# Softmax denominators of two pairs of heads in one chain of VectorE instructions, with new engine orders

## Chip, cores and metric

The kernel runs on the 8 cores of one Trainium2 chip. Each core works on 2 of the 16 batch elements and none of them exchanges data with another. The metric is the device time in microseconds (us) of the slowest core; differences are judged against 2%. Names used below: PE is TensorE, DVE is VectorE, ACT is ScalarE, POOL is GpSimd, SP is SyncE.

## Reference

Cross-attention with a gate, then a feed-forward layer with a top-1 choice among 8 LoRA experts, both with residuals, all in float32.

```python
x = x + tanh(g_xattn) * xattn(layernorm(x), ctx, mask)     # x, ctx: 16 x 256 x 256
x = x + tanh(g_ffn) * ffn(layernorm(x))

def xattn(x, context, mask):                # 16 heads of 64
    q = x @ Wq; k, v = split(context @ Wkv)
    sim = clip(where(mask, q k^T * 64 ** -0.5, -max), -5, 5)
    return (softmax(sim) @ v) @ Wo + bo

def ffn(x):                                 # D = 256, F = 1024, 8 experts of rank 4
    top1 = argmax(softmax(x @ gate_W.T + gate_b))
    base = x @ wi_W.T + wi_b
    inter = relu(base + (x @ lora_A[top1].T) @ lora_B[top1].T)
    return inter @ wo_W.T + wo_b
```

## The kernel before

Each core runs five instruction queues (PE, ACT, DVE, POOL, and SP for the loads and stores). The order on each queue is a hand-over list of units, written as a string: TENSOR_ORDER, SCALAR_ORDER, VECTOR_ORDER, GPSIMD_ORDER and SYNC_ORDER. An entry "k 1.2" is unit k of batch element 1 with index 2. An engine works strictly in its list's order; semaphores tie the lists together.

Precision: every operand of a matmul is split into a rounded high part and a low remainder (names _hi and _lo), and three products (hi hi, lo hi, hi lo) are summed. For most units ACT makes the high part out of PSUM or of a loaded weight buffer (entries "hi:" for weights), and DVE or POOL subtracts to make the remainder (entries "lo:" for weights). So the entry "q 0.1" stands in TENSOR_ORDER for the matmuls, in SCALAR_ORDER for the high part and in VECTOR_ORDER for the remainder. A remainder of DVE also frees the PSUM bank (two g_ps banks in turn serve all units but scores and apply).

Attention works on pairs of heads, 8 pairs per batch element, p = 0 to 7; two pairs make a group g, 4 per batch element. A pair goes through: scores (PE, into s_ps), clip (DVE, L920, by bound, which the entry bounds makes from the mask, L911), probs (ACT: two exponentials, L537 and L538; POOL: the low remainder, L498, or DVE for half of a pair named in VECTOR_ORDER), apply (PE, L668, into one of two o_ps banks; the value operand has columns of ones, so that the same matmuls give the denominators), den (ACT: L544 and L545 copy the denominators into a quarter of o_raw), norm (DVE: inverts the denominators and multiplies), o (ACT and POOL: high and low part of two pairs, oT). Apply p+2 waits until norm has read the o_ps bank of p (semaphore o_normed). Clip p+2 waits for apply p.

In norm the denominators lie along the free dimension of one row per block, all 32 rows of it alike. A transposing instruction turns blocks of 32 x 32 (L825), the reciprocal works on every 32nd column only (L827), and a second transposing instruction spreads the result back (L829). Two products follow (L832 and L833).

After all 8 pairs: wo (projection), x2 and its statistics, x2T (transposition on PE), gate and choose (expert, DVE), downT, up and add_lora, y, store. The feed-forward of batch element 0 lies among the attention of element 1. The entries fill are matmuls on a constant at the start, where PE has no work yet.

## Time and profile before

| what | value |
|---|---|
| time, median of 3 runs | 133.84 us (133.01 to 142.21) |
| profiled execution | 134.72 us, span of its slowest core (6) 132.9 us |
| spans of the 8 cores | 129.9 to 132.9 us |
| PE busy | 122.7 us (92%), 1002 matmul records |
| DVE busy | 96.2 us (72%) |
| ACT busy | 84.2 us (63%) |
| POOL busy | 81.5 us (61%) |
| granted PE clock of core 6 | 1.000 of full speed over the span |

The span is the time from a core's first to its last instruction; the time of an execution holds what lies around it as well. Busy shares are shares of the span of core 6. Ends of matmuls are modelled, so a busy PE can hide short waits; where a wait matters, its starts are compared.

### The profile page before, as it was taken

What the parts mean: (1) busy time and instruction counts of PE and PEld (TensorE: products, weight loads), DVE (VectorE), ACT (ScalarE), POOL (GpSimd) and SP (SyncE); (2) the same over time, 40 slices, a digit from 0 to 9 for tenths busy, and PEclk for the clock granted to TensorE, in tenths of its full rate; (3) what the DMA queues carried; (4) which work ended last, traced back from release to release, by engine and by line L of the source; (5) the groups of instructions that cost most, each with busy time, mean ns of one, the idle gap of its engine ahead of it and who ended that gap; (6) DMA issues with size and microseconds to landing.
All of it is one profiled execution on the core that took longest, in us unless ns stands there. A gap on an engine that the chain in (4) does not pass through costs nothing.

```text
span 132.9 us, 2671 instructions; the slowest of 8 cores (129.9 to 132.9 us)
## 1 busy us (share of the span) xinstructions
PE 122.7 (92%) x1002; PEld 113.9 (86%) x1002; DVE 96.2 (72%) x207; ACT 84.2 (63%) x132; POOL 81.5 (61%) x67
## 2 busy tenths in 40 slices
...
DMA packets 4332, 9.39 MB, mean 71 GB/s; under 512 B 608, under 2 KB 1120, under 8 KB 4320
## 3 DMA queue, kind: packets, MB, share of 16 engines
...
q14 instruction: 4, 0.03, 0.1%
HBM read 8.70 MB, written 0.52 MB: 69 GB/s over the span
## 4 chain that ended last, share of the span: by engine, by line
PE 48%; DVE 17%; POOL 11%; DMA 8%; ACT 6%; issue 6%; SPq 2%; DVEq 0%; POOLq 0%
PE o_ps L668 10%; DMA w_buf<-in_Wv 8%; PE g_ps L786 7%; PE g_ps L685 5%; POOL probs_lo_part L498 5%; PE s_ps L647 5%; PE s_ps L729 4%; PE g_ps L714 4%; PE s_ps L766 4%; PE g_ps L700 4%; DVE exp_s L920 3%; POOL oT_lo L474 2%; DVE bound L911 2%; POOL wi_lo L468 2%; ACT probs_hi_part L537 2%
## 5 line engine op out<-in xcount | busy, mean ns | idle before, releaser
L498 POOL TENSOR_TENSOR probs_lo_part<-exp_s,probs_hi_part 128x1024 fp32r<-128x1024 f32 x16 | 39.3, 2456 | 10.9 <-ACT exp_s L538 10.8
L920 DVE SCALAR_TENSOR_TENSOR exp_s<-s_ps,bound 128x1024 f32<-128x1024 f32 x16 | 19.5, 1217 | 2.2 <-PE s_ps L647 1.6
L537 ACT ACTIVATE probs_hi_part<-exp_s 128x1024 fp32r<-128x1024 f32 x16 | 16.9, 1056 | 1.0 <-DVE exp_s L920 0.9
L538 ACT ACTIVATE exp_s<-exp_s 128x1024 f32<-128x1024 f32 x16 | 16.7, 1045 | 0.0
L474 POOL TENSOR_TENSOR oT_lo<-o_raw,oT_hi 128x512 fp32r<-128x512 f32 x8 | 10.5, 1309 | 3.7 <-ACT oT_hi L522 3.7
L668 PE MATMUL o_ps<-probs_hi_part,v_hi 128*128 128x256 f32 x64 | 10.7, 289 | 0.2 <-issue 0.2
L668 PE MATMUL o_ps<-probs_lo_part,v_hi 128*128 128x256 f32 x64 | 10.7, 289 | 0.1
L668 PE MATMUL o_ps<-probs_hi_part,v_lo 128*128 128x256 f32 x64 | 10.2, 282 | 0.0
L668 PEld LDWEIGHTS o_ps<-probs_hi_part,v_hi 128*128 128x128 f32 x64 | 8.7, 188 | 1.0 <-issue 0.4
L668 PEld LDWEIGHTS o_ps<-probs_lo_part,v_hi 128*128 128x128 f32 x64 | 8.7, 191 | 0.8 <-POOL probs_lo_part L498 0.7
L522 ACT ACTIVATE oT_hi<-o_raw 128x512 fp32r<-128x512 f32 x8 | 5.0, 629 | 6.3 <-DVE o_raw L833 5.3
L668 PEld LDWEIGHTS o_ps<-probs_hi_part,v_lo 128*128 128x128 f32 x64 | 8.8, 190 | 0.0
L786 PE MATMUL g_ps<-wf_hi,inter_hi 128*128 128x256 f32 x32 | 8.0, 289 | 0.1
L468 POOL TENSOR_TENSOR wq_lo<-w_buf,wq_hi 128x512 fp32r<-128x512 f32 x2 | 3.6, 1798 | 7.0 <-ACT wq_hi L522 7.0
L786 PE MATMUL g_ps<-wf_lo,inter_hi 128*128 128x256 f32 x32 | 7.8, 283 | 0.0
L685 PE MATMUL g_ps<-xT_hi,wq_hi 128*128 128x256 f32 x32 | 5.4, 290 | 2.6 <-DVE xT_lo L795 2.3
L825 DVE STREAM_TRANSPOSE den_T<-o_raw 128x256 f32<-128x256 f32 x16 | 7.0, 438 | 0.9 <-ACT o_raw L545 0.6
L685 PEld LDWEIGHTS g_ps<-xT_hi,wq_hi 128*128 128x128 f32 x32 | 4.4, 188 | 3.7 <-DVE xT_lo L795 2.5
L829 DVE STREAM_TRANSPOSE o_raw<-den_inv 128x256 f32<-128x256 f32 x16 | 7.1, 446 | 0.6
L799 DVE BATCH_NORM_STATS2 stats<-x_in 128x6 f32<-128x256 f32 x6 | 2.4, 421 | 6.9 <-DMA x_in<-in_x 6.8
L647 PE MATMUL s_ps<-qT_hi,kT_hi 64*128 64x256 f32 x64 | 7.4, 308 | 0.0
L544 ACT ACTIVATE o_raw<-o_ps 64x256 f32<-64x256 f32 x16 | 6.1, 381 | 1.8 <-PE o_ps L668 1.5
...
## 6 DMA issues: line engine op xcount, KB each, us to landing
w_buf<-in_Wk SPq DMA_DIRECT2D x4, 256.0 KB, 8.2
w_buf<-in_Wq SPq DMA_DIRECT2D x4, 256.0 KB, 10.4
...
x_in<-in_x SPq DMA_DIRECT2D x3, 256.0 KB, 5.1
c_in<-in_ctxT SPq DMA_DIRECT2D x2, 256.0 KB, 7.6
```

The lines of the kernel that those rows point to most:

```text
L468: pool.tensor_tensor(w[1], buf, as_f32(w[0]), ALU.subtract).then_inc(split[name][k], 1)
L474: pool.tensor_tensor(oT[1][:, 2 * k:2 * k + 2, :], o_raw[:, s:s + 2, :], as_f32(oT[0][:, 2 * k:2 * k + 2, :]), ALU.subtract).then_inc(o_lo ...
L498: pool.tensor_tensor(lo, exp_s[:, k % 2, heads, :, :], as_f32(hi), ALU.subtract) \
L537: act.activation(probs[0][:, k % 2, :, :, :], c, ACT.Exp, scale=SCALE).then_inc(exp_hi, 1)
L538: act.activation(c, c, ACT.Exp, scale=SCALE).then_inc(exp_done, 1)
L647: last = pe.matmul(s_ps[a][:, h, j, :], kT[kp][rows, slot, a, keys], qT[qp][rows, slot, a, :], start=j == 0 and n == 0, stop=j == JC - 1 a ...
L668: last = pe.matmul(o_ps[k % 2][:, h, :], v[vp][:, j, k, h:h + 2, :].rearrange("k a d -> k (a d)"), probs[pp][:, k % 2, h, j, :], start=n = ...
L685: last = pe.matmul(ps[:, T * a:T * a + T], wq[wp][:, c, cols], xT[xp][:, c, :], start=n == a == c == 0, stop=n == 2 and a == 1 and c == KC ...
L786: last = pe.matmul(ps[:, 0:D], inter[ip][:, f, 128 * k:128 * k + 128], wf[wp][:, f, :], start=n == f == wp == 0, stop=n == 1 and f == FC - 1)
L825: dve.transpose(den_T[:, :], o_raw[:, slot, :]).then_inc(den_turned, 1)
L829: dve.transpose(o_raw[:, slot, :].rearrange("p (a b) -> p a b", b=32), den_inv[:, :, None].to_broadcast([128, T // 32, 32])).then_inc(inv_ ...
L920: last = dve.scalar_tensor_tensor(exp_s[:, k % 2, :, :, :].rearrange("p h j t -> p (h j) t"), s_ps[k % 2][:, :, :, :].rearrange("p h j t - ...
```

## The change

The entry norm now takes a group of two pairs, and its index counts groups. It waits until den has copied both pairs' denominators, turns 512 columns in one instruction, inverts 16 columns in one, spreads 512 columns in one, and then multiplies with two products for each pair. The products and their semaphore (o_normed, one count for each pair) stay as they were. The buffers den_T and den_inv double. Three semaphores count groups in place of pairs.

All five orders are written anew. Among the differences: bounds stands ahead of the remainders k 0.1, wv 0.0 and q 0.0 on DVE; half of the remainder of probs 0.0 is made on DVE; the load of ctx 0.0 stands ahead of wk 0.0, and wq 0.0 ahead of wk 0.1; four fill entries stand in place of two; apply entries stand in adjacent twos or close to each other, with other units between the groups; add_lora 1.0 to 1.2 stand ahead of up 1.3; lo:wf 0.1 is on DVE in place of POOL, and hi:gate on ACT in place of DVE.

```diff
 TENSOR_ORDER = (
-    "fill 0.172, k 0.0, fill 0.173, xT 0.0, k 0.1, q 0.0, v 0.0, scores 0.0, v 0.1, q 0.1, scores 0.1, v 0.2, "
-    "q 0.2, apply 0.0, k 0.2, v 0.3, scores 0.2, scores 0.3, apply 0.1, k 0.3, q 0.3, scores 0.4, scores 0.5, "
-    "xT 1.0, apply 0.2, k 1.0, q 1.0, apply 0.3, v 1.0, q 1.1, scores 0.6, scores 0.7, apply 0.4, apply 0.5, "
-    "k 1.1, scores 1.0, scores 1.1, v 1.1, apply 0.6, q 1.2, apply 0.7, v 1.2, scores 1.2, scores 1.3, k 1.2, "
-    "k 1.3, apply 1.0, q 1.3, apply 1.1, wo 0.0, wo 0.1, apply 1.2, scores 1.4, scores 1.5, apply 1.3, x2T 0.0, "
-    "v 1.3, gate 0.0, scores 1.6, scores 1.7, apply 1.4, downT 0.0, up 0.0, apply 1.5, add_lora 0.0, up 0.1, "
-    "add_lora 0.1, apply 1.6, up 0.2, apply 1.7, add_lora 0.2, up 0.3, add_lora 0.3, wo 1.0, wo 1.1, y 0.0, "
-    "x2T 1.0, y 0.1, gate 1.0, up 1.0, up 1.1, up 1.2, downT 1.0, up 1.3, add_lora 1.0, add_lora 1.1, "
-    "add_lora 1.2, add_lora 1.3, y 1.0, y 1.1")
+    "fill 0.315, k 0.0, fill 0.313, fill 0.310, fill 0.311, xT 0.0, k 0.1, q 0.0, v 0.0, scores 0.0, v 0.1, "
+    "scores 0.1, q 0.1, v 0.2, apply 0.0, scores 0.2, scores 0.3, q 0.2, k 0.2, apply 0.1, v 0.3, k 0.3, "
+    "scores 0.4, scores 0.5, q 0.3, xT 1.0, apply 0.2, apply 0.3, k 1.0, q 1.0, scores 0.6, scores 0.7, q 1.1, "
+    "v 1.0, apply 0.4, apply 0.5, v 1.1, k 1.1, scores 1.0, scores 1.1, apply 0.6, q 1.2, v 1.2, apply 0.7, "
+    "k 1.2, scores 1.2, scores 1.3, k 1.3, q 1.3, apply 1.0, apply 1.1, wo 0.0, wo 0.1, apply 1.2, scores 1.4, "
+    "scores 1.5, apply 1.3, x2T 0.0, scores 1.6, v 1.3, gate 0.0, apply 1.4, scores 1.7, downT 0.0, apply 1.5, "
+    "up 0.0, add_lora 0.0, up 0.1, add_lora 0.1, apply 1.6, apply 1.7, up 0.2, add_lora 0.2, up 0.3, wo 1.0, "
+    "wo 1.1, add_lora 0.3, y 0.0, x2T 1.0, y 0.1, gate 1.0, up 1.0, up 1.1, downT 1.0, up 1.2, add_lora 1.0, "
+    "add_lora 1.1, add_lora 1.2, up 1.3, add_lora 1.3, y 1.0, y 1.1")
 SCALAR_ORDER = (
-    "hi:wk 0.0, ctx 0.0, hi:wk 0.1, k 0.0, hi:wq 0.0, xT 0.0, hi:wv 0.0, k 0.1, tanh 0.0, hi:wq 0.1, q 0.0, "
+    "ctx 0.0, hi:wk 0.0, hi:wq 0.0, k 0.0, hi:wk 0.1, xT 0.0, hi:wv 0.0, k 0.1, q 0.0, hi:wq 0.1, hi:wq 0.2, "
...
-    "den 1.1, probs 1.3, o 1.0, den 1.2, hi:wi 0.1, probs 1.4, x2T 0.0, v 1.3, den 1.3, o 1.1, probs 1.5, "
-    "den 1.4, downT 0.0, probs 1.6, den 1.5, up 0.0, probs 1.7, den 1.6, up 0.1, o 1.2, hi:wf 0.1, den 1.7, "
-    "up 0.2, o 1.3, up 0.3, x2T 1.0, downT 1.0, up 1.0, up 1.1, up 1.2, up 1.3")
+    "den 1.1, probs 1.2, probs 1.3, o 1.0, den 1.2, x2T 0.0, den 1.3, probs 1.4, hi:wi 0.1, v 1.3, o 1.1, "
+    "probs 1.5, den 1.4, downT 0.0, probs 1.6, den 1.5, probs 1.7, up 0.0, o 1.2, den 1.6, up 0.1, den 1.7, "
+    "up 0.2, hi:wf 0.1, o 1.3, up 0.3, x2T 1.0, downT 1.0, up 1.0, up 1.1, up 1.2, up 1.3")
 VECTOR_ORDER = (
-    "x_stats 0.0, x_stats 0.1, x_norm 0.0, k 0.0, lo:wk 0.1, xT 0.0, lo:wq 0.0, k 0.1, lo:wv 0.0, q 0.0, "
-    "bounds 0.0, v 0.0, clip 0.0, v 0.1, lo:wv 0.1, q 0.1, x_stats 1.0, clip 0.1, v 0.2, x_stats 1.1, q 0.2, "
+    "x_stats 0.0, x_stats 0.1, x_norm 0.0, k 0.0, lo:wk 0.1, xT 0.0, lo:wq 0.0, bounds 0.0, k 0.1, lo:wv 0.0, "
+    "q 0.0, v 0.0, clip 0.0, v 0.1, lo:wv 0.1, clip 0.1, probs 0.0, q 0.1, clip 0.2, v 0.2, x_stats 1.0, q 0.2, "
...
-    "x2_stats 0.0, x2_stats 0.1, clip 1.4, x2_norm 0.0, norm 1.2, x2T 0.0, clip 1.5, v 1.3, norm 1.3, "
-    "choose 0.0, clip 1.6, norm 1.4, clip 1.7, up 0.0, norm 1.5, norm 1.6, up 0.1, norm 1.7, x2 1.0, "
-    "x2_stats 1.0, up 0.2, x2 1.1, x2_stats 1.1, up 0.3, x2_norm 1.0, y 0.0, x2T 1.0, y 0.1, choose 1.0, up 1.0, "
-    "up 1.1, up 1.2, up 1.3, y 1.0, y 1.1")
+    "clip 1.2, clip 1.3, norm 1.0, x2 0.0, x2_stats 0.0, x2 0.1, x2_stats 0.1, clip 1.4, x2_norm 0.0, clip 1.5, "
+    "x2T 0.0, norm 1.1, v 1.3, choose 0.0, clip 1.6, clip 1.7, norm 1.2, up 0.0, up 0.1, norm 1.3, x2 1.0, "
+    "lo:wf 0.1, x2_stats 1.0, up 0.2, x2 1.1, x2_stats 1.1, up 0.3, x2_norm 1.0, y 0.0, x2T 1.0, choose 1.0, "
+    "y 0.1, up 1.0, up 1.1, up 1.2, up 1.3, y 1.0, y 1.1")
 SYNC_ORDER = (
-    "w:wk 0.0, ctx 0.0, x 0.0, w:wk 0.1, w:wq 0.0, w:wv 0.0, smalls 0.0, w:wq 0.1, w:gate 0.0, w:wq 0.2, "
+    "ctx 0.0, w:wk 0.0, x 0.0, w:wq 0.0, w:wk 0.1, w:wv 0.0, smalls 0.0, w:gate 0.0, w:wq 0.1, w:wq 0.2, "
...
-        den_T = sb("den_T", [128, T])
-        den_inv = sb("den_inv", [128, T // 32])
+        den_T = sb("den_T", [128, 2 * T])
+        den_inv = sb("den_inv", [128, 2 * T // 32])
...
-            def norm_o(b, p):
-                slot = p % 4
-                wait(dve, den_copied, b, p)
+            def norm_o(b, g):
+                two = o_raw[:, 2 * (g % 2):2 * (g % 2) + 2, :]
+                wait(dve, den_copied, b, 2 * g + 1)
...
-                dve.transpose(den_T[:, :], o_raw[:, slot, :]).then_inc(den_turned, 1)
-                dve.reciprocal(den_inv[:, :], den_T[:, 0:T:32]).then_inc(inverted, 1)
-                dve.transpose(o_raw[:, slot, :].rearrange("p (a b) -> p a b", b=32),
-                              den_inv[:, :, None].to_broadcast([128, T // 32, 32])).then_inc(inv_spread, 1)
+                dve.transpose(den_T[:, :], two.rearrange("p a t -> p (a t)")).then_inc(den_turned, 1)
+                dve.reciprocal(den_inv[:, :], den_T[:, 0:2 * T:32]).then_inc(inverted, 1)
+                dve.transpose(two.rearrange("p a (c e) -> p (a c) e", e=32),
+                              den_inv[:, :, None].to_broadcast([128, 2 * T // 32, 32])).then_inc(inv_spread, 1)
...
+                for p in (2 * g, 2 * g + 1):
+                    slot = p % 4
+                    dve.tensor_tensor(o_raw[0:64, slot, :], o_ps[p % 2][0:64, 0, :], o_raw[0:64, slot, :], ALU.mult)
+                    dve.tensor_tensor(o_raw[64:128, slot, :], o_ps[p % 2][64:128, 1, :], o_raw[64:128, slot, :],
+                                      ALU.mult).then_inc(o_normed, 1)
```

The waits between the three instructions of the chain are as before and left out of the diff.

## Rows read from the trace of the kernel before

**Rows 1.** Spans and granted clock by core

```profile
core 2: 130.4 us, clock 0.997
...
core 6: 132.9 us, clock 1.000
```

**Rows 2.** Loads: issue to landing; Wq and small on core 6, Wq on 2

```profile
w_buf<-in_Wq SPq DMA_DIRECT2D x1, 256.0 KB, 9.8
...
rows_in<-in_small SPq DMA_DIRECT2D x1, 261.5 KB, 10.8
...
w_buf<-in_Wq SPq DMA_DIRECT2D x1, 256.0 KB, 6.3
```

**Rows 3.** Page of core 6: busy times; the chain by engine

```profile
PE 122.7 (92%) x1002; PEld 113.9 (86%) x1002; DVE 96.2 (72%) x207; ACT 84.2 (63%) x132; POOL 81.5 (61%) x67
...
PE 48%; DVE 17%; POOL 11%; DMA 8%; ACT 6%; issue 6%; SPq 2%; DVEq 0%; POOLq 0%
```

**Rows 4.** Chain of core 6, in order of time: start, length, what

```profile
35.27 1.40 PE g_ps L685 x12
...
54.09 1.63 PE s_ps L647 x24
...
60.15 1.44 PE o_ps L668 x12
...
124.26 6.00 PE g_ps L786 x48
```

**Rows 5.** TensorE's timeline, core 6: q 0.0, k 0.2, x2T 0.0, wo 1.0

```profile
14.31 0.74 PE L685 MATMUL g_ps<-xT_hi,wq_hi 128*128 128x256 f32 x4 [2.33 <-DVE xT_lo L795]
...
27.66 0.63 PE L700 MATMUL g_ps<-cT_hi,wk_hi 128*128 128x256 f32 x4
...
82.11 0.60 PE L614 MATMUL g_ps<-ident,x2n 128*128 128x128 f32 x4
...
103.19 0.28 PE L729 MATMUL s_ps<-wo_hi,oT_hi 128*128 128x256 f32 x1
```

**Rows 6.** One stretch of core 6: length, busy time (instructions) by engine

```profile
82.10:103.20 21.10, 18.86 (x155) 17.18 (x154) 18.79 (x47) 16.03 (x27) 17.61 (x10) 1.00 0.00 1
```

**Rows 7.** Groups by line, core 6: count, busy, mean ns, idle before

```profile
L498 POOL TENSOR_TENSOR probs_lo_part<-exp_s,probs_hi_part 128x1024 fp32r<-128x1024 f32 x16 | 39.3, 2456 | 10.9 <-ACT exp_s L538 10.8
...
L920 DVE SCALAR_TENSOR_TENSOR exp_s<-s_ps,bound 128x1024 f32<-128x1024 f32 x16 | 19.5, 1217 | 2.2 <-PE s_ps L647 1.6 <-PE o_ps L668 0.5
...
L825 DVE STREAM_TRANSPOSE den_T<-o_raw 128x256 f32<-128x256 f32 x16 | 7.0, 438 | 0.9 <-ACT o_raw L545 0.6
...
L833 DVE TENSOR_TENSOR o_raw<-o_ps,o_raw 64x256 f32<-64x256 f32 x16 | 6.8, 428 | 0.2
...
L795 DVE TENSOR_TENSOR kT_lo<-g_ps,kT_hi 128x512 fp32r<-128x512 f32 x8 | 5.5, 688 | 1.3 <-ACT kT_hi L522 1.2
...
L544 ACT ACTIVATE o_raw<-o_ps 64x256 f32<-64x256 f32 x16 | 6.1, 381 | 1.8 <-PE o_ps L668 1.5
...
L827 DVE RECIPROCAL den_inv<-den_T 128x8 f32<-128x8 f32 x16 | 3.3, 204 | 0.6
```

**Rows 8.** VectorE's timeline, core 6: bounds and clip 0.0

```profile
17.60 2.57 DVE L911 TENSOR_SCALAR bound<-rows_in 128x4 f32<-128x4 uint8 x2
...
20.20 1.23 DVE L920 SCALAR_TENSOR_TENSOR exp_s<-s_ps,bound 128x1024 f32<-128x1024 f32 x1
```

**Rows 9.** VectorE's timeline, core 6: choice of experts, first and last instruction

```profile
88.25 0.17 DVE L840 TENSOR_TENSOR logits<-g_ps,rows_in 128x16 f32<-128x16 f32 x1
...
90.21 0.22 DVE L795 TENSOR_TENSOR down_s<-x2n,down_s 128x64 fp32r<-128x64 f32 x1
```

**Rows 10.** GpSimd's timeline, core 6: wq 0.1's split and v_lo's fill

```profile
15.91 2.31 POOL L468 TENSOR_TENSOR wq_lo<-w_buf,wq_hi 128x512 fp32r<-128x512 f32 x1 [7.04 <-ACT wq_hi L522]
...
19.17 0.96 POOL L492 MEMSET v_lo<- 128x1024 f32 x1
```

**Rows 11.** SyncE's timeline, core 6: issue of the small inputs' load

```profile
3.53 0.43 SPq L422 DMA_DIRECT2D rows_in<-in_small  x1
```

More of the change, by code:

```diff
@@ L242, in gated_cross_attention_and_lora_ffn @@
         clipped = event("clipped", NP)
-        den_turned = event("den_turned", NP)
-        inverted = event("inverted", NP)
-        inv_spread = event("inv_spread", NP)
+        den_turned = event("den_turned", NG)
+        inverted = event("inverted", NG)
+        inv_spread = event("inv_spread", NG)
         o_normed = event("o_normed", NP)
```

11 lines of the change are left out of this document (4 added, 7 removed), and 31 rows, old and new, of tables (GPSIMD_ORDER, SCALAR_ORDER, SYNC_ORDER, VECTOR_ORDER).

## The prediction

> **What bounds the kernel now.** I read the spans of the cores first, then the page's busy times and chain, then TensorE's own timeline, and last the lists of VectorE, ScalarE and GpSimd around the changed steps. The slowest core's span is 132.9 us, 2.5 longer than core 2's [rows 1]. The difference arises at the start: on the slow core the first Wq piece landed 9.8 us after its issue, on core 2 after 6.3 [rows 2]. VectorE is busy for 72% of the span, yet it holds 17% of the chain that ended last, against TensorE's 48% [rows 3]. So the question is where TensorE waits for VectorE.
>
> For that I hold TensorE's stretches against its units when they run without a wait [rows 4]: 1.40 us for a q, k, v or up unit, 1.44 for an apply, 1.63 for two scores, 3.0 for a wo or y. The five other kinds (xT, x2T, gate, downT, add_lora) are short, some 0.117 us per matmul by the same rows (1.40/12). The four stretches begin and end where [rows 5] shows. From q 0.0 to the end of apply 0.0 are 13.35 us (27.66 - 14.31). They hold three q and three v units, two scores and one apply, 11.5 us, so 1.9 are waits. The middle, to x2T 0.0 at 82.11, is 54.45 us. Fifteen q, k and v units (21.0), twelve scores (9.8), eleven applies (15.8), two wo (6.0) and xT make 53.0, so 1.4 are waits. The third stretch, to wo 1.0 at 103.19, is 21.1 us. Five v and up units (7.0), two scores (1.6), four applies (5.8) and 26 short matmuls (3.0) make 17.4, so 3.7 are waits. The view of that stretch shows 2.24 us of TensorE idle (21.10 - 18.86) [rows 6]; the rest hides in the modelled ends of matmuls. The tail, from 103.19 to 130.26, has 0.7 us of waits by the same count (six wo and y units 18.0, four up 5.6, the short ones 2.8). In sum 7.7 us of 132.9 can be had by better order; TensorE's work itself is not touched.
>
> **The change part by part.** *One chain for two pairs.* A pair costs two transposes (0.438 each), a reciprocal (0.204) and two products (0.428) [rows 7]. The double transpose is not in the trace. Operations on 512 and 1024 columns take 0.688 and 1.217 [rows 7], so 256 columns more cost 0.27; a transpose of 512 is then 0.71 by that estimate, and at most 0.88 if it doubles. I take 0.71: the two transposes have one fixed part each. The reciprocal of 16 columns stays at 0.2. VectorE saves per group 4 x 0.44 - 2 x 0.71 + 0.2 = 0.54 us (0.2 if the transposes double), 4.3 over eight groups (1.6). VectorE is not the bound, so this counts at nothing unless it ends a wait.
>
> *The wait it adds.* The first pair's result now waits for the second pair's apply. After apply 2g+1 ends there come two copies on ScalarE (0.76, twice [rows 7]'s 0.381), then 0.71 + 0.2 + 0.71 and the first pair's products, 0.86. With the gaps that is 3.4 us, or 3.7 with doubled transposes, until o_normed lets apply 2g+2 start, since there are only two o_ps banks. Before, a pair had its own chain and a whole apply between. What TensorE does in the meantime is read from the new order with [rows 4]: 6.2 us ahead of apply 0.2 (v, k, two scores, q, xT), 7.2 ahead of 0.4, 4.4 ahead of 0.6, 5.8 ahead of 1.0, 5.7 ahead of 1.2, 4.0 ahead of 1.4 (x2T, one score, v, gate) and 3.3 ahead of 1.6 (two up, two add_lora). Queued behind a norm on VectorE stand a q, k or v remainder and the next clips, which now come up to 3.5 us later; TensorE waits for those through its g_ps and s_ps banks, and in the walks below that ends no wait later than the norm itself.
>
> *The start.* The bounds on VectorE took 2.57 us in two instructions [rows 8], where a 128x16 operation takes 0.17 [rows 9]. They ran while GpSimd was busy without a gap: their end, 20.17, is 0.04 after that of GpSimd's fill of v_lo (19.17 + 0.96) [rows 10]. The clip of the first scores began right behind, at 20.20. The new order puts the bounds before the second k remainder. GpSimd is idle there: its next operation splits wq 0.1, rounded on ScalarE only after q 0.0. So the bounds should take some 0.35 (two by 0.17), at most 2.57. They need the small inputs, landed at 14.3 (3.53 + 10.8 [rows 2, 11]); VectorE comes to them at 14.8. In the new load order wk 0.1 comes fifth and inherits the late landing, 12.4 (2.6 + 9.8). Then xT is copied at 12.95, k 0.1 ends at 14.4 and q 0.0 starts there, 0.1 later than before. The wv remainder ends at 16.95, q's at 17.5, and clip 0.0 begins at 18.65 in place of 20.20. TensorE loses 0.2 ahead of v 0.0's last third, and reaches the end of apply 0.0 at 24.95 without q 0.2 done. The same work stood at 26.26 before (27.66 - 1.40). That is 1.3 us; on core 2's landings the same walk gives 0.95. I take 0.8, since each switch between scores and full-height matmuls costs 0.1 and the new order has one or two more. Both extra fills lie where TensorE waits for x; they can delay xT by 0.2, inside k 0.1's cover. VectorE takes half of probs 0.0's remainder; apply 0.0 asks for it 0.95 after its start, when both halves are done.
>
> *The middle.* The five gaps of this stretch have covers of 4.4 and more. Apply 0.2 alone waits 0.5, as norm 0.0 starts only when den 0.1 comes, behind probs 0.2, k 0.3 and two weight copies on ScalarE. Two waits of the old order, behind xT 1.0 and in apply 0.5, together about half of the 1.4, go. Gain 0.2, between a loss of 1.4 (the stretch's 1.4 doubled) and a gain of 0.7 (halved). Work that changes engine there, gate's rounding to ScalarE, the split of the first wo piece to GpSimd and of the second to VectorE, is done some 20 us ahead of its use by the same walk, and the late loads (wi and wf's second pieces, behind both residuals on SyncE's queue) over 10: nothing.
>
> *The third stretch.* Here covers are short. After apply 1.3, den 1.3 stands behind the copy of x2T (about 1.0 us), so apply 1.4 is let go at 4.4 against a cover of 4.0: wait 0.4. Its low part comes from probs 1.4, done on ScalarE at 3.7 and on GpSimd (2.36 to 2.46, [rows 7]) at 6.1, against 5.35: 0.75. The choice of experts (2.1, from 88.25 to 90.43 [rows 9]) stands behind norm 1.1, now of two pairs, and v 1.3, and ends near 8.2 where TensorE comes to downT at 7.5: 0.7. Apply 1.5's low part is next on GpSimd, 0.7. Norm 1.2 stands behind clip 1.7, which waits for apply 1.5: clip (1.2) and 2.5 against 3.3 of cover, and den 1.5 behind probs 1.6: 0.75. Wo 1.0's last quarter needs the last norm: 0.4. With a further scores switch that is 3.9, in place of 3.7: a loss of 0.2, between a gain of 1.9 (half the waits) and a loss of 3.
>
> *The tail.* The last normalisation of x2 is ready before y 0.0 ends (remainder of up 0.3 and three statistics steps lie ahead of it), so the wait ahead of x2T 1.0 goes, and add_lora 1.0 to 1.2 stand ahead of up 1.3, so that y 1.0 finds its first activation. Together 0.6 of the 0.7. GpSimd's split of wf 0.1 moves to VectorE (1.2) and is done before y 0.0 by 1.4 us; without that margin it would cost its excess.
>
> The sum is 0.8 + 0.2 - 0.2 + 0.6 = 1.4 us. The profiled execution took 134.72, 1.8 beyond its span, and would take 133.3. It stands 0.9 above the median of the runs, 133.84, as its slow core got its loads late. Taken off the median: **132.4**. A change under 2% (2.7 us) can hardly be told from none in this kernel.
>
> **The rivals.** *The saved VectorE time counts.* If the choice and the last norms come early enough, two thirds of the third stretch's 3.9 go too: 132.4 - 2.5 = 129.9. For it: VectorE holds 17% of the chain. Against: there GpSimd's 2.4 us operations end as many waits.
>
> *The new wait takes more than the change gives.* If the queue ahead of each norm is q longer than the 3.4 us, the gaps stall by 3.4 + q less the cover. At q = 1 that is 1.5 us in sum, about what I count; at 2, 4.5 (1.0 + 1.4 + 2.1); at 2.5, 6.3. It decides from q = 1.5, where the further 1.5 us use up the gain, and gives 135.4 at 2 and 137.2 at 2.5. For it: clips of 1.2 and copies of 0.6 stand ahead of norms everywhere. Against: four covers are 5.7 or more.
>
> *The bounds wait at their new place.* If the small inputs land after GpSimd has begun on wq 0.1, VectorE stops for 2.2 us more, ahead of the wv remainder, and the start loses 1.4 in place of 0.8 gained: 134.6. On the slow core 2 us lie between. The Trainium skill ("SBUF — State Buffer", Who interferes with whom) says that VectorE and GpSimd share one port pair as a lock, held for a whole instruction, the later one standing still. The trace agrees: the bounds ended with GpSimd's fill, and by that rule their price is set by who comes first, as in this rival.
>
> **How the numbers follow.** The forecast has 0.52 (131.3 to 133.5 by the start's 0.8 +- 0.5 and the third stretch's +- 0.6), the VectorE rival 0.24, the new wait 0.12, the bounds 0.12. The range reaches to 129.8 and 135.3, over the VectorE rival and the bounds, and leaves out most of the new wait. Faster by over 2% (below 131.2): the VectorE rival and 0.03 of the forecast, 0.27. Slower by over 2% (above 136.5): two thirds of the new wait, 0.08. Within: 0.65.
>
> **What would show it.** Bounds of 0.2 us each with clip 0.0 some 1.5 us earlier against the end of xT's copy; transposes of 0.71; TensorE waits of 0.4 to 0.8 ahead of applies 0.2, 1.4, 1.5, 1.6 and of downT; no wait ahead of x2T 1.0. I am wrong if the waits in the third stretch sum to under 2 or over 6 us, or if bounds still take over 1 us.

## The result, and the profile after

The changed kernel took 134.81 us (median of 20 runs) beside 134.18 for the kernel before: ratio **1.0078**, 95% interval 1.0047 to 1.011. I had forecast 132.4 us, a gain of 1.4; by the ratio it is a loss of 1.0, clear of noise, but under the 2% by which differences are judged here. The medians are of all executions, while the ratios leave out those in which a die ran at a lowered clock (e13 and e14 met too few others and have no ratio).

The spans and granted clocks of two cores after, which answer to [rows 1]:

```profile
core 2: 131.7 us, clock 1.000
...
core 5: 132.8 us, clock 0.987
```

The page of the slowest core after, core 5, its busy times and its chain by engine (to [rows 3]):

```profile
PE 124.0 (93%) x1010; PEld 116.6 (88%) x1010; DVE 93.6 (70%) x184; ACT 84.1 (63%) x133; POOL 76.7 (58%) x66
...
PE 75%; DVE 7%; DMA 5%; POOL 5%; ACT 4%; issue 2%; SPq 1%; DVEq 0%
```

VectorE lost 2.6 us of busy time and 23 instructions, and the kernel got slower: its busy time was not the bound.

To see where, I divided TensorE's timeline of every core at q 0.0, x2T 0.0, wo 1.0, y 0.0 and its end, as [rows 5] did, and took the median of the eight cores, which differ less within a stretch than in their starts. "joined" is one chain for two pairs, "pairs" one chain for each; ratios are to before, with 95% intervals.

| kernel | q 0.0 to x2T 0.0 | to wo 1.0 | to y 0.0 | to the end | ratio |
|---|---|---|---|---|---|
| before | 67.73 | 21.09 | 5.92 | 21.12 | 1 |
| after | 67.25 | 22.54 | 6.22 | 20.61 | 1.0078 (1.0047 to 1.011) |
| e1 before's orders, joined | 80.59 | 26.61 | 9.31 | 21.14 | 1.1626 (1.1566 to 1.1686) |
| e2 after's orders, pairs | 69.19 | 23.62 | 7.03 | 20.60 | 1.0423 (1.0364 to 1.0481) |
| e3 wi's work early | 69.12 | 22.33 | 7.09 | 20.61 | 1.0256 (1.0207 to 1.0306) |
| e4 e3 and two more moves | 69.11 | 24.88 | 7.10 | 20.61 | 1.0443 (1.040 to 1.0486) |
| e5 wi's work early, clear of x2 | 67.25 | 21.51 | 7.09 | 20.61 | 1.0153 (1.0086 to 1.022) |
| e6 norm 1.2 in pairs | 67.17 | 23.06 | 5.99 | 20.61 | 1.0172 (1.011 to 1.0234) |
| e7 e5, e6 and reordering | 67.18 | 20.03 | 8.55 | 20.61 | 1.0149 (1.0098 to 1.0201) |
| e8 scores 1.7 earlier | 67.23 | 22.43 | 6.16 | 20.61 | 1.0066 (1.0007 to 1.0126) |
| e9 e7 and norm 1.3 in pairs | 67.23 | 20.01 | 7.33 | 20.61 | 0.9965 (0.9928 to 1.0002) |
| e10 before's third stretch, pairs | 67.23 | 21.08 | 5.92 | 20.81 | **0.992** (0.9888 to 0.9951) |
| e11 before's third stretch, joined | 67.24 | 25.93 | 8.08 | 20.81 | 1.0486 (1.0422 to 1.055) |
| e12 e9 and probs 1.7 halved | 67.25 | 19.52 | 8.04 | 20.61 | 1.0007 (0.997 to 1.0043) |
| e15 before, bounds moved | 67.16 | 21.09 | 5.92 | 21.12 | 1.0007 (0.9965 to 1.005) |
| e16 before, bounds and tail | 67.15 | 21.09 | 5.93 | 20.83 | 0.9942 (0.9898 to 0.9986) |
| e17 e10 again | 67.24 | 21.09 | 5.91 | 20.81 | 0.9922 (0.9887 to 0.9957) |

After gains 0.48 and 0.51 us in the first and the last column. From x2T 0.0 to y 0.0 it loses 1.75 (28.76 against 27.01): the third stretch with wo behind it, since add_lora 0.3 (0.24) stands in the next column now. That makes a loss of 0.76 on the median core; e8 below shows what the slowest core, which sets the time, has on top. TensorE's rows of it on core 2, after (start, length, operation, and in brackets the idle time ahead and what ended it); the first and the last answer to [rows 5]:

```profile
79.78 0.60 PE L613 MATMUL g_ps<-ident,x2n 128*128 128x128 f32 x4
...
85.42 0.71 PE L667 MATMUL o_ps<-probs_hi_part,v_hi 128*128 128x256 f32 x4 [1.30 <-DVE o_raw L833]
...
88.27 0.44 PE L750 MATMUL g_ps<-ident,down_s 128*128 128x128 f32 x2
...
90.52 0.74 PE L667 MATMUL o_ps<-probs_lo_part,v_hi 128*128 128x256 f32 x4 [0.87 <-POOL probs_lo_part L497]
...
95.24 0.71 PE L667 MATMUL o_ps<-probs_hi_part,v_hi 128*128 128x256 f32 x4 [0.65 <-issue]
...
98.19 0.63 PE L765 MATMUL g_ps<-x2T_hi,wi_hi 128*128 128x256 f32 x4
99.51 0.74 PE L765 MATMUL g_ps<-x2T_hi,wi_lo 128*128 128x256 f32 x4 [0.69 <-POOL wi_lo L467]
...
102.24 0.28 PE L728 MATMUL s_ps<-wo_hi,oT_hi 128*128 128x256 f32 x1
```

The window over the same stretch (length, busy time and instructions of PE, PEld, DVE, ACT, POOL, then the granted clock), to [rows 6]:

```profile
79.78:102.24 22.46, 18.84 (x152) 17.17 (x151) 17.59 (x38) 17.71 (x28) 17.57 (x10) 1.00 0.00 1
```

TensorE's busy time is the same (18.84 against 18.86, though add_lora 0.3 is no longer in it), so it is waiting: 3.62 us idle against 2.24. In order: 1.30 ahead of apply 1.4, none ahead of downT, 0.87 inside apply 1.5 for GpSimd's low part, 0.65 ahead of apply 1.6, 0.69 inside up 0.2 for the low part of wi.

The joined chain 1.1 on VectorE (to [rows 7]):

```profile
81.85 0.71 DVE L823 STREAM_TRANSPOSE den_T<-o_raw 128x512 f32<-128x512 f32 x1
82.60 0.25 DVE L825 RECIPROCAL den_inv<-den_T 128x16 f32<-128x16 f32 x1
82.89 0.71 DVE L827 STREAM_TRANSPOSE o_raw<-den_inv 128x512 f32<-128x512 f32 x1
...
84.06 0.43 DVE L833 TENSOR_TENSOR o_raw<-o_ps,o_raw 64x256 f32<-64x256 f32 x1
...
84.95 0.43 DVE L833 TENSOR_TENSOR o_raw<-o_ps,o_raw 64x256 f32<-64x256 f32 x1
```

The first pair is free at 84.49, so this chain did not end the wait at 85.42, though the trace names it. ScalarE's rows beside it show what did:

```profile
83.75 1.04 ACT L521 ACTIVATE wi_hi<-w_buf 128x1024 fp32r<-128x1024 f32 x1
84.70 0.58 ACT L521 ACTIVATE v_hi<-g_ps 128x512 fp32r<-128x512 f32 x1
```

Apply 1.4 also needs the high part of v 1.3, copied by 85.28, behind the rounding of the second wi piece. That piece is late on GpSimd too, behind probs 1.7:

```profile
97.06 2.39 POOL L467 TENSOR_TENSOR wi_lo<-w_buf,wi_hi 128x1024 fp32r<-128x1024 f32 x1
```

At the start the bounds did what was forecast. VectorE's bounds and clip 0.0, core 2 (to [rows 8]):

```profile
12.92 0.23 DVE L911 TENSOR_SCALAR bound<-rows_in 128x4 f32<-128x4 uint8 x2
...
17.25 1.21 DVE L920 SCALAR_TENSOR_TENSOR exp_s<-s_ps,bound 128x1024 f32<-128x1024 f32 x1
```

### The profile page after: what moved, and what is told of

Its sections match the earlier page's. It is cut to its first block, busy times and chain, and to the rows that moved or that the text cites. A ratio compares the mean times of both kernels' runs of the same rounds, so it can differ in the third digit from the quotient of the medians.

```text
span 132.8 us, 2665 instructions; the slowest of 8 cores (130.9 to 132.8 us)
## 1 busy us (share of the span) xinstructions
PE 124.0 (93%) x1010; PEld 116.6 (88%) x1010; DVE 93.6 (70%) x184; ACT 84.1 (63%) x133; POOL 76.7 (58%) x66
## 4 chain that ended last, share of the span: by engine, by line
PE 75%; DVE 7%; DMA 5%; POOL 5%; ACT 4%; issue 2%; SPq 1%; DVEq 0%
PE o_ps L667 16%; PE s_ps L646 9%; PE g_ps L684 9%; PE g_ps L713 8%; PE g_ps L699 8%; PE g_ps L785 7%; DMA x_in<-in_x 5%; PE s_ps L728 5%; PE g_ps L728 4%; PE s_ps L765 4%; PE g_ps L765 2%; POOL wi_lo L467 2%; POOL probs_lo_part L497 2%; ACT probs_hi_part L536 2%; ACT exp_s L537 1%
## 5 line engine op out<-in xcount | busy, mean ns | idle before, releaser
L497 POOL TENSOR_TENSOR probs_lo_part<-exp_s,probs_hi_part 128x1024 fp32r<-128x1024 f32 (+1 forms) x16 | 37.5, 2346 | 13.5 <-ACT exp_s L537 13.5
L667 PE MATMUL o_ps<-probs_hi_part,v_hi 128*128 128x256 f32 x64 | 11.2, 299 | 2.8 <-issue 1.5
L667 PEld LDWEIGHTS o_ps<-probs_hi_part,v_hi 128*128 128x128 f32 x64 | 9.2, 198 | 3.9 <-issue 3.4
L667 PE MATMUL o_ps<-probs_hi_part,v_lo 128*128 128x256 f32 x64 | 10.7, 290 | 0.0
L667 PEld LDWEIGHTS o_ps<-probs_lo_part,v_hi 128*128 128x128 f32 x64 | 9.2, 200 | 0.1
L460 POOL TENSOR_TENSOR rstd<-var_eps,neg_half 128x2 f32<-128x2 f32 x4 | 2.8, 697 | 8.2 <-DVE var_eps L807 8.1
L794 DVE TENSOR_TENSOR qT_lo<-g_ps,qT_hi 128x512 fp32r<-128x512 f32 x8 | 5.5, 689 | 2.5 <-ACT qT_hi L521 2.4
L832 DVE TENSOR_TENSOR o_raw<-o_ps,o_raw 64x256 f32<-64x256 f32 x16 | 6.7, 417 | 0.5
L833 DVE TENSOR_TENSOR o_raw<-o_ps,o_raw 64x256 f32<-64x256 f32 x16 | 6.8, 428 | 0.2
L521 ACT ACTIVATE qT_hi<-g_ps 128x512 fp32r<-128x512 f32 x8 | 4.7, 593 | 3.3 <-PE g_ps L684 3.3
L794 DVE TENSOR_TENSOR v_lo<-g_ps,v_hi 128x512 fp32r<-128x512 f32 x8 | 5.5, 688 | 1.9 <-ACT v_hi L521 1.8
```

Of the source, the lines that this page charges most:

```text
L497: pool.tensor_tensor(lo, exp_s[:, k % 2, heads, :, :], as_f32(hi), ALU.subtract) \
L667: last = pe.matmul(o_ps[k % 2][:, h, :], v[vp][:, j, k, h:h + 2, :].rearrange("k a d -> k (a d)"), probs[pp][:, k % 2, h, j, :], start=n = ...
L794: dve.tensor_tensor(out_, in_, as_f32(hi), ALU.subtract).then_inc(done, 1)
```

## Experiments

**Theory 1**: the joined chain costs, since a first pair waits for the second pair's apply and then for 2.6 us in place of 2.0. **Theory 2**: the loss is other work set in the way, the second wi piece above all, and an order cures it with the joining kept.

**e1, the joining alone.**

```
- ..., norm 0.0, q 0.3, xT 1.0, norm 0.1, clip 0.4, ...      VectorE, before
+ ..., q 0.3, xT 1.0, norm 0.0 (both pairs), clip 0.4, ...   and so for all eight groups
```

> The orders of before, with the joined norm at the place of the later norm of each two pairs; nothing else of the change. If the joined chain itself is what costs (theory 1), apply 1.4 must wait until the first pair's product some 1.1 us after its old start (83.64 + 0.71 + 0.25 + 0.71 + 0.86 = 86.2 against 85.11) and apply 1.6 some 2.5 to 3 us (93.66 + 2.5 against 93.31), and the middle loses at the same place: 4 us or more above before, ratio 1.03 or more. If the merge costs nothing and the loss comes from where other work was moved (theory 2): within 0.5 us of before, ratio 0.996 to 1.004.

Theory 1, and over five times its least figure: +21.5 us. On core 2, which lost least clock (0.977 over the span), the four columns sum to 133.8 in place of 115.9, so most of it is waiting. TensorE's waits ahead of applies, core 2:

```profile
41.40 1.19 PE L667 MATMUL o_ps<-probs_hi_part,v_hi 128*128 128x256 f32 x4 [4.24 <-issue]
...
76.38 0.71 PE L667 MATMUL o_ps<-probs_hi_part,v_hi 128*128 128x256 f32 x4 [2.90 <-issue]
...
98.15 0.71 PE L667 MATMUL o_ps<-probs_hi_part,v_hi 128*128 128x256 f32 x4 [1.18 <-issue]
```

They are the gaps of the prediction (an apply of the next group against the chain of this one), here with the old order's short covers. The apply behind the longest runs at 1.19 in place of 0.71. The windows behind the first and the second wait (the granted clock is the third number from the end):

```profile
41.40:44.00 2.60, 2.60 (x12) 2.60 (x13) 0.77 (x2) 0.00 (x0) 0.06 (x1) 0.50 0.00 0
76.40:79.00 2.60, 2.60 (x22) 2.60 (x23) 2.28 (x4) 0.64 (x1) 2.60 (x2) 1.00 0.80 262
```

Behind 4.24 us of idle time TensorE was granted the lower of its two levels (1.2 of 2.4 GHz), behind 2.90 the full one.

**e2, the orders alone.**

```
- norm 1.1 (one chain)        VectorE, after
+ pair 1.2, pair 1.3          two chains at the same place; so for all eight
```

> The orders of after, with each joined norm taken apart again into the two chains of before, one behind the other at the same place. Theory 1 (the joined chain costs): apply 1.6 starts 0.6 us earlier (its first pair is done 92.5 + 2.0 in place of 92.5 + 2.6) and the third stretch gets 0.6 to 1.0 shorter than after's 22.5; ratio to before about 1.000. Theory 2 (the moved weight work costs): apply 1.4 keeps its 1.3 us wait for the high part of v 1.3 and up 0.2 its 0.7; VectorE's 0.5 us more per group delay the choice and norm 1.3, and the ratio stays at 1.008 or rises to 1.012.

Neither theory's figure: 5.6 us slower than before by its ratio, some 4.6 slower than after. So joining pays in these orders, as long as both pairs are done at the joined place: they leave VectorE no room for 0.5 us more per group, and x2T comes 1.9 later. Each half of the change is bad alone; the two are fitted to each other. The same wait ahead of apply 1.4 stands under its true name here:

```profile
89.31 0.86 PE L667 MATMUL o_ps<-probs_hi_part,v_hi 128*128 128x256 f32 x4 [1.28 <-ACT v_hi L521]
```

**e3, wi's second piece early.**

```
  ScalarE: - probs 1.4, hi:wi 0.1, v 1.3      + hi:wi 0.1, x2T 0.0, den 1.3, probs 1.4, v 1.3
  GpSimd:  - probs 1.7, lo:wi 0.1, o 1.2      + x2_rstd 0.0, lo:wi 0.1, x2_bias 0.0
```

> After, with the second wi piece rounded on ScalarE ahead of the copy of x2T (ScalarE idles 2.9 us there) and split on GpSimd ahead of the bias of x2, in place of behind probs 1.4 and behind probs 1.7; the merge stays. Theory 2 (these two slips are the loss): the wait of 0.7 in up 0.2 goes, apply 1.4 starts some 0.8 us earlier, at the joined norm's first product, though its second third then waits for the low part of v 1.3 (behind norm 1.1 on VectorE); third stretch 22.5 to 21.6 on a core of full clock, and those cores that fell to half clock after the 1.3 us gap gain 0.4 more if the gap is cut; ratio to before about 1.000. Theory 1 (the joined norm holds the applies anyway): only the 0.7 of up 0.2 or less, ratio 1.003 to 1.008.

Neither: ratio 1.0256, with x2T itself 1.9 us late. The normalisation of x2 on VectorE:

```profile
78.97 2.72 DVE L812 TENSOR_SCALAR x2n<-x,moments,rstd 128x256 f32<-128x256 f32 x2
```

and the split that I had put beside it on GpSimd:

```profile
78.85 2.37 POOL L467 TENSOR_TENSOR wi_lo<-w_buf,wi_hi 128x1024 fp32r<-128x1024 f32 x1 [0.65 <-ACT wi_hi L521]
```

The two instructions take 0.73 us in after, where GpSimd is idle; here they end at 81.69, shortly behind the end of the split (81.22).

**e4, two more moves on top.**

```
  TensorE: - apply 1.4, scores 1.7            + scores 1.7, apply 1.4
  ScalarE: - o 1.1, probs 1.5                 + probs 1.5, o 1.1
```

> The former, and also scores 1.7 ahead of apply 1.4 on TensorE (it fills the gap while the joined norm runs) and probs 1.5 ahead of o 1.1 on ScalarE (so that GpSimd starts the low part of probs 1.5 at 86.3 in place of 88.1). The merge stays. If order alone decides (theory 2): the wait of 0.9 in apply 1.5 goes and apply 1.5 ends 1.5 to 1.9 us earlier; third stretch 20 to 20.8 us, ratio to before 0.990 to 0.994, faster than before with the merge in. Theory 1: apply 1.4 and apply 1.6 still wait for the joined norms, stretch over 21.5, ratio above 0.997.

Worse again, and for the same reason. VectorE's last two steps of the choice of experts, 0.2 us each in after:

```profile
89.53 1.64 DVE L871 CAST down_s<-x2n 128x64 fp32r<-128x64 f32 x1
91.08 1.33 DVE L794 TENSOR_TENSOR down_s<-x2n,down_s 128x64 fp32r<-128x64 f32 x1
```

GpSimd beside them, its low part of probs 1.5 moved forward, and o 1.1:

```profile
88.74 2.37 POOL L497 TENSOR_TENSOR probs_lo_part<-exp_s,probs_hi_part 128x1024 fp32r<-128x1024 f32 x1 [0.68 <-ACT exp_s L537]
91.07 1.26 POOL L473 TENSOR_TENSOR oT_lo<-o_raw,oT_hi 128x512 fp32r<-128x512 f32 x1
```

The cast ends with the first, the subtraction with the second, and downT then waits 2.64 us. The 1.8 us that GpSimd idles ahead of probs 1.5 in after are not slack: the choice needs them.

**e5, the same work clear of x2.**

```
  GpSimd:  - x2_rstd 0.0, lo:wi 0.1, x2_bias 0.0, o 1.0, probs 1.4      (of e3)
           + x2_rstd 0.0, x2_bias 0.0, o 1.0, lo:wi 0.1, probs 1.4
```

> After, with the second wi piece rounded ahead of the copy of x2T on ScalarE as in the run where it was moved early, but split on GpSimd between o 1.0 and probs 1.4, so that no GpSimd operation stands beside the normalisation of x2 (0.73 us in after, 2.72 us where the split lay beside it). If the GpSimd operation beside it was what made x2T late there, x2T comes when it does in after (67.3 us behind q 0.0, not 69.1) and the 0.7 us wait in up 0.2 is gone: third stretch 21.5 to 21.9 on a core at full clock, ratio to before 1.000 to 1.004. If the early rounding itself was the harm, x2T stays at 69.1 and the ratio at 1.02.

x2T is back at 67.25, so it was the neighbour on GpSimd. The third stretch shrinks by 1.0 as expected, but wo grows by 0.9 and the time gains nothing. TensorE's waits, core 2:

```profile
83.83 0.71 PE L667 MATMUL o_ps<-probs_hi_part,v_hi 128*128 128x256 f32 x4 [0.45 <-DVE o_raw L833]
...
85.49 0.71 PE L667 MATMUL o_ps<-probs_hi_part,v_lo 128*128 128x256 f32 x4 [0.95 <-DVE v_lo L794]
...
102.74 0.39 PE L728 MATMUL s_ps<-wo_hi,oT_hi 128*128 128x256 f32 x1 [0.61 <-ACT oT_hi L521]
```

The 1.30 us split into the joined norm (0.45) and v 1.3's remainder behind it on VectorE (0.95); the 0.69 turned up as wo's wait for the last o. So the two slips of theory 2 cover waits that the joined chains would cause anyway; that no order at all cures it is not shown.

**e6, one group in pairs.**

```
- clip 1.6, clip 1.7, norm 1.2
+ clip 1.6, pair 1.4, clip 1.7, pair 1.5
```

> After, with only the joined norm 1.2 taken apart into two chains of one pair, the first ahead of clip 1.7 (VectorE idles 2.1 us there), the second at the old place. Theory 1 (there the first pair waits for the second): the 0.65 us wait ahead of apply 1.6 goes; third stretch 0.5 to 0.7 shorter than after's 22.5, ratio to before 1.003. If the next wait takes it back (the low part of wi in up 0.2, GpSimd until 99.45), under 0.2 us.

The wait of 0.65 ahead of apply 1.6 is gone, and comes back as GpSimd's: 0.51 in apply 1.7 and 1.13 in up 0.2. No gain.

**e7, all together.**

```
  e5 and e6, and on TensorE:
- apply 1.4, scores 1.7, downT 0.0, apply 1.5, up 0.0, ..., apply 1.6, apply 1.7, up 0.2
+ scores 1.7, apply 1.4, downT 0.0, up 0.0, apply 1.5, ..., apply 1.6, up 0.2, apply 1.7
```

> The two former together, and scores 1.7 ahead of apply 1.4, up 0.0 ahead of apply 1.5, up 0.2 ahead of apply 1.7, with ScalarE and VectorE following. All other groups stay joined. If the loss of the third stretch is a matter of place alone, the waits of 0.65, 0.87 and 0.69 go and half of the 1.30: third stretch 20.0 to 20.8 us (before 21.1 with 0.24 more work in it), ratio to before 0.988 to 0.995. If the joined norms 1.1 and 1.3 and GpSimd's products bind, over 21.5 and a ratio above 1.000.

The third stretch does what was expected, 20.03. Then everything is lost at wo, which waits for the one norm of that stretch whose end counts and that is still joined:

```profile
103.14 0.39 PE L729 MATMUL s_ps<-wo_hi,oT_hi 128*128 128x256 f32 x1 [2.06 <-ACT oT_hi L522]
```

VectorE had idled 2.65 us until that norm, with the first pair's denominators copied since 96.98:

```profile
98.83 0.71 DVE L827 STREAM_TRANSPOSE den_T<-o_raw 128x512 f32<-128x512 f32 x1 [2.65 <-ACT o_raw L545]
```

On cores that kept the full clock, x2T 0.0 to y 0.0 takes 28.6 us in after and e5, and 28.4 to 28.5 in e6 and e7: hardly anything moved. That the ratios of e5, e6 and e7 (1.015 to 1.017) are worse than after's goes with their other cores, where the clock fell: in e6 the third stretch takes 22.45 us on the three cores at full clock and up to 24.62 on the others.

**e8, work into the gap.**

```
- scores 1.6, v 1.3, gate 0.0, apply 1.4, scores 1.7
+ scores 1.6, v 1.3, gate 0.0, scores 1.7, apply 1.4
```

> After, with scores 1.7 ahead of apply 1.4 on TensorE and nothing else: 0.9 us of work goes into the 1.30 us gap, apply 1.4 and the transpose of the down-projection can start no earlier. At full clock a gain of 0.2 us or less. If the gap is what brings the half clock (0.57 to 0.65 granted in 86 to 90 us on four cores of after), those cores keep the full clock, every core's third stretch is 22.2 to 22.4, and the ratio to before falls to 1.004 to 1.006; if the clock falls for another reason, no change.

The gap of 1.30 fell to 0.39, and 0.82 came ahead of downT; at full clock nothing is gained. The clock: in after, cores 1, 3, 5 and 6 were granted 0.57 to 0.68 in 86 to 90 us, near the lower level, behind the 1.30 us in which TensorE did nothing; here core 0 alone, at 0.62. The window 86 to 90 of core 1 after:

```profile
86.00:90.00 4.00, 4.00 (x26) 3.55 (x27) 2.72 (x10) 2.74 (x6) 2.31 (x1) 0.57 0.02 4
```

and of core 1 in this run:

```profile
86.00:90.00 4.00, 2.64 (x18) 2.17 (x18) 2.85 (x11) 3.87 (x7) 2.23 (x2) 1.00 0.02 4
```

Cores that fell took 22.6 to 22.9 us for the stretch in after, the others 22.43 to 22.46: up to 0.45. One profile of each is too little, but the mean clock of every core is on record for all executions that the ratios count: it is below 0.99 in 31 of 408 core spans of before, in 100 of 152 of after, in 16 of 24 of e6, which keeps a gap of 1.28 there, in 17 of 64 here, and in none of the 152 of e10 and e17. In after those spans have a median of 132.0 us, the others of 131.4; as the slowest core sets the time, this is a part of the 1.0 us lost. So with the gap partly filled the clock falls less often, as forecast. The length of a gap alone does not decide it, as 2.90 us of idle time did not bring it in e1; and what it is worth in time is not shown, as the ratios (1.0066 and 1.0078) can't be told apart.

**e9, the last norm in pairs as well.**

```
- up 0.1, norm 1.3        VectorE, e7
+ up 0.1, pair 1.6, pair 1.7
```

> The run with all orders together, and the last joined norm 1.3 taken apart as well (first pair as soon as den 1.6 is copied, where VectorE idles 2.65 us; second pair behind den 1.7). Groups 0.0 to 1.1 stay joined. If the joined last norm is what wo 1.0 waits for (2.06 us there), the last o is rounded 1.3 us earlier: x2T to y 0.0 27.2 to 27.4 us in place of 28.6 (before 27.0), ratio to before 0.992 to 0.998. If something else holds the last o, the wait stays at 2 us and the ratio near 1.010.

As expected of theory 1: 1.2 us less at wo, its wait 0.86 in place of 2.06, x2T to y 0.0 27.34, ratio 0.9965.

**e10 and e11, the old third stretch with pairs, and joined.** The pair that decides: after everywhere but from x2T 0.0 to y 0.0, where both have the orders of before; they differ in the joining of three groups alone.

```
  VectorE, from x2_norm 0.0 to x2 1.0:
  e10: pair 1.2, x2T 0.0, clip 1.5, v 1.3, pair 1.3, choose 0.0, clip 1.6, pair 1.4, clip 1.7, up 0.0,
       pair 1.5, pair 1.6, up 0.1, pair 1.7
  e11: x2T 0.0, clip 1.5, v 1.3, norm 1.1, choose 0.0, clip 1.6, clip 1.7, up 0.0, norm 1.2, up 0.1, norm 1.3
```

> After up to x2T 0.0 and from y 0.0 on; between them the orders of before, with a chain for each pair. If the loss sits in this stretch alone, x2T to y 0.0 takes before's 27.0 us in place of 28.6 while the rest keeps after's gains (0.5 ahead of x2T, 0.4 in the tail): ratio to before 0.991 to 0.995, the fastest so far. If the gains of the rest were bought by the loss here, the time comes back elsewhere and the ratio is 1.000 or more.

> The same, but with the joined norms in that stretch, each at the place of its later pair; the only difference from the run with pairs is the joining of three groups. Theory 1: apply 1.4, apply 1.6 and wo 1.0 wait for the joined chains, some 1.1, 2.9 and 0.9 us by the run with the merge alone and the 3.5 us of a joined chain against 2.0: x2T to y 0.0 31 us or more, ratio 1.02 or more. Theory 2: as with pairs.

e10 gives before's 27.0 us and keeps 0.50 ahead of x2T 0.0 and 0.31 in the tail: 0.992, and 0.9922 when run again (e17). It beats both kernels, by under 2%. e11 is 7.6 us slower than e10 (140.19 against 132.59). TensorE's waits on a core at full clock, core 2 of e11:

```profile
85.93 0.71 PE L668 MATMUL o_ps<-probs_hi_part,v_hi 128*128 128x256 f32 x4 [1.17 <-issue]
...
97.41 0.71 PE L668 MATMUL o_ps<-probs_hi_part,v_hi 128*128 128x256 f32 x4 [2.89 <-issue]
...
107.10 0.39 PE L729 MATMUL s_ps<-wo_hi,oT_hi 128*128 128x256 f32 x1 [1.84 <-ACT oT_hi L522]
```

None of the three is in e10's trace. They sum to 5.9; x2T to y 0.0 is 32.5 us on this core (24.45 + 8.08) against 27.0, and more where the clock fell.

**e12, GpSimd relieved.**

```
- clip 1.7, up 0.0, pair 1.5, up 0.1                   VectorE, e9
+ clip 1.7, up 0.0, pair 1.5, probs 1.7 (half), up 0.1
```

> The run with the last norm in pairs, and half of the low part of probs 1.7 on VectorE behind the second chain of group 1.2, the other half on GpSimd (1.3 in place of 2.4 us). If GpSimd's 2.4 us are what apply 1.7 waits for (it starts when ScalarE is done with probs 1.7, 94.7, and ends at 97.2), apply 1.7's last third comes 0.7 to 0.9 earlier, x2T to y 0.0 26.3 to 26.7, ratio to before 0.985 to 0.993. If VectorE's copies slow down beside GpSimd or the last norm is pushed back, no gain over the run without it.

The third stretch gets 0.5 shorter (19.52), but VectorE's half took 1.15 us beside GpSimd's, against 0.84 for probs 0.0's in after; VectorE then has no gap up to the last norm, whose second chain starts 19.9 us after x2T 0.0 on core 2 (19.5 in e9), and wo takes 0.7 more. No gain.

**e13 to e17, what the gains need.** The bounds moved alone in the kernel before; then also after's tail; pairs throughout.

```
  VectorE: - k 0.1, lo:wv 0.0, q 0.0, bounds 0.0      + bounds 0.0, k 0.1, lo:wv 0.0, q 0.0
  second kernel also, TensorE: - up 1.2, downT 1.0, up 1.3, add_lora 1.0   + downT 1.0, up 1.2, add_lora 1.0
           VectorE: + lo:wf 0.1 behind x2 1.0, choose 1.0 ahead of y 0.1         GpSimd: - lo:wf 0.1
```

> The kernel before, with the bounds moved on VectorE from behind q 0.0's remainder to ahead of the remainder of k 0.1, and nothing else. If the forecast of the start holds (bounds 0.23 in place of 2.57 us, clip 0.0 some 1 us earlier, 0.7 us for TensorE that is kept): q 0.0 to x2T 0.0 in 67.0 to 67.3 us in place of 67.7, the rest as before, ratio 0.994 to 0.997. If the middle waits for something else, as its gaps are set by VectorE and ScalarE further on, the time is swallowed: 67.6 or more, ratio 0.998 to 1.002.

> The former, and after's orders of the tail on TensorE, VectorE and GpSimd (add_lora 1.0 to 1.2 ahead of up 1.3, the second wf piece split on VectorE). The tail takes 20.6 to 20.8 us in place of 21.1: ratio 0.990 to 0.994, as the run with the old third stretch, if neither gain has anything to do with the joined norms. If that run's gain ahead of x2T came from the joined norms of the groups 0.0 to 1.0, this one stays at 0.995 to 0.998.

Both gave no ratio and were run again.

> The bounds moved alone, a second time. On the two cores at full clock q 0.0 to x2T 0.0 took 67.16 and 67.55 us the first time, so 0.2 to 0.5 under before's 67.7: ratio 0.996 to 0.999.

> Bounds and tail, every pair with its own chain, a second time. On the six cores at full clock the first time: 67.0 to 67.7, 21.08, 5.93 and 20.8 us, the same as the run with the old third stretch, whose first groups are joined. If joining has no part in the gains: ratio 0.991 to 0.995, equal to that run within 0.002. If it has: 0.996 or more.

> The run with the old third stretch a second time, beside the other two: 0.992 again, between 0.989 and 0.995.

The bounds alone give 0.57 us ahead of x2T (67.16), as much as all of after (0.48); by the clock the ratio, 1.0007, can't tell that from nothing. With the tail it is 0.9942, within its interval the same as e17, whose first five groups are joined. So the gains come without any joining.

## Why the prediction was wrong

**What bounds the kernel**: right against before. VectorE's busy time fell by 2.6 us without use, and TensorE's waits decided.

**One chain for two pairs**: right. The transposes took 0.71 as estimated, the reciprocal 0.25 (forecast 0.2), and against before the saving counted at nothing. Yet the new orders lean on it: without it they are 4.6 us slower (e2). The Trainium skill ("VectorE: DVE Perf Modes", Rules for kernel authors) advises for chained VectorE operations to "Minimize op *count*". Here the kernel with fewer operations is 4.6 us the quicker one in one set of orders (after against e2) and 7.6 us the slower one in another (e11 against e10), so the orders around the chain decide.

**The start**: right in its mechanism. The bounds took 0.23 in place of 2.57, and clip 0.0 came 1.1 us earlier against q 0.0 on core 2 (4.72 against 5.77; forecast 1.5 on the slow core). Up to the end of apply 0.0 it gave 0.63 of the 0.8 (11.20 us from q 0.0, against 13.23 less q 0.2's 1.40). The start and the middle together were to give 1.0 and gave 0.48. That the bounds' 2.57 came from GpSimd beside them fits e3 and e4. There the Trainium skill ("SBUF — State Buffer", Who interferes with whom) agrees with the trace: by it a VectorE instruction in a two-port mode takes turns with GpSimd's instructions, and one with two inputs in SBUF with those that read SBUF.

**The middle**: forecast +0.2. The new wait ahead of apply 0.2 was 0.54 (forecast 0.5), on core 2:

```profile
36.86 0.71 PE L667 MATMUL o_ps<-probs_hi_part,v_hi 128*128 128x256 f32 x4 [0.54 <-issue]
```

Of the start's 0.63 the 0.48 are left at x2T 0.0, so the middle lost 0.15. The bounds alone are worth 0.57 up to there (e15).

**The third stretch** is the step that failed: a loss of 0.2 was forecast, 1.75 came (1.45 up to wo 1.0, 0.30 from there to y 0.0). By the prediction's own count core 2 holds 5.3 us of waits up to wo 1.0 (22.46 less 17.4 without add_lora 0.3's 0.24), where it had 3.9; its sign of being wrong, over 6, was set too wide to see that. Of its waits, those by the joined chain and by GpSimd were right: 0.65 ahead of apply 1.6 (forecast 0.75), 0.87 in apply 1.5 (0.7). None came ahead of downT or in wo (0.7 and 0.4). Two errors lie behind it. The smaller one: I dismissed the second wi piece because its load lands over 10 us ahead of use, and did not follow its rounding and its split through the queues of ScalarE and GpSimd, as for a moved step one must. They make apply 1.4 wait 1.30 (forecast 0.4 and 0.75 for its two parts) and up 0.2 wait 0.69. The larger one: I set one list of waits against another, as if each could be had or lost by itself. e5, e6 and e7 removed them one after the other, and the time did not fall, as the next link then waited. What counts is when the last pair is through. Core 2 of before, x2T 0.0, what follows apply 1.7, and wo 1.0:

```profile
79.57 0.60 PE L614 MATMUL g_ps<-ident,x2n 128*128 128x128 f32 x4
...
98.09 0.40 PE L774 MATMUL g_ps<-downT,lora_w 128*128 128x256 f32 x2
...
100.67 0.28 PE L729 MATMUL s_ps<-wo_hi,oT_hi 128*128 128x256 f32 x1
```

Apply 1.7 ends 18.5 us after x2T 0.0 in before and 18.4 in after (98.19 there); in both GpSimd's low part of probs 1.7 comes shortly ahead of that. From there before has 2.6 us to wo 1.0, as up 0.2 is done in the waits ahead, and the last o is ready in time; after has 4.05, with up 0.2 still to do (1.40, and 0.69 of waiting), and a joined last norm that would keep wo waiting if up 0.2 came earlier (e7). With pairs in groups 1.2 and 1.3 and the moves of e7 (e9) most of the loss is gone, and with before's order and pairs in all three groups (e10) all of it. How it divides between the joining and the order is not shown for after's own orders, as no run has them with each pair at its own place; in before's order of this stretch the joining alone costs 7.6 us (e11).

**The tail**: half right. It gave 0.51 from y 0.0 on where 0.6 was forecast, but the wait ahead of x2T 1.0 did not go. Before, after and e16, core 2 of each:

```profile
110.04 0.63 PE L614 MATMUL g_ps<-ident,c_in 128*128 128x128 f32 x4 [0.39 <-DVE c_in L813]
...
111.60 0.63 PE L613 MATMUL g_ps<-ident,c_in 128*128 128x128 f32 x4 [0.17 <-DVE c_in L812]
...
109.56 0.63 PE L613 MATMUL g_ps<-ident,c_in 128*128 128x128 f32 x4 [0.38 <-DVE c_in L812]
```

In e16, with the new tail and add_lora 0.3 at its old place ahead of wo, the wait is as before and the column 20.83. So the order of add_lora and up 1.3 is worth 0.3; the other 0.2 came with add_lora 0.3 (0.24) standing ahead of y 0.0, which pays for it one column earlier.

**The rivals**: none came as written. The nearest is the new wait that takes more than the change gives, which I gave 0.12: the time went its way, but the gaps of applies 0.2 and 1.6 stalled by 0.54 and 0.65, no more than the forecast had, so its longer queue was not the cause. The four covers of 5.7 and more hold (the one wait of an apply ahead of x2T 0.0 in core 2's trace is the 0.54). VectorE's saved time gave nothing beyond the forecast, and the bounds did not wait at their new place.

**The profiled start**: after's q 0.0 is 0.4 later (12.30), with x landing at 7.28 in place of 6.81 (medians). That is within the spread of the runs: e1, which has the load order of before, has x at 7.22 and q 0.0 at 12.24, e5 with after's load order 6.64 and 11.80.
